# Twelve-layer latent transformer on eight cores: Softplus' logarithm ahead of the exponentials, wider weighing of 32 heads, fold parts and zero products moved

### What does this kernel compute?

```python
# L0_attn (a0): gated recurrence; Softplus of a constant vector
alpha = jnp.exp(-C * jax.nn.softplus(forget_lambda) * jax.nn.sigmoid(recurrence_gate))
# L1_attn (a1): 32 heads of 2 dims, mask of the 3 most similar tokens
attn = jax.nn.softmax(heads(q) @ heads(k) / sqrt(2) + mask); ao = attn @ heads(v)
# L2_ffn (f2): 16 experts of 176, top 6, and a shared expert
body = lambda acc, e: acc + c_e[:, None] * _swiglu(x, w13_e, w2_e)
# L3_xattn (x3): 16 heads on a latent context of 257 keys
q_r  = ((x @ Wq) @ w_kc_q) @ W_qr;  k_r = kv_rope @ W_kr     # per head
out  = (softmax(q_r @ k_r.T) @ kv_rope) @ w_kc_kv.T @ Wo
# L3_ffn (q3): BitNet-like layer on quantised activations and weights
x = x + _L0_xattn_ref(_layernorm(x), ctx_512, ...)   # x0, then a0, f0, x1, a1, f1, x2, m2, f2, x3, a3, q3
```

### What was edited?

- x0: DVE's start of Softplus moves into the layer norm; Exp and Ln of it on ScalarE both run before the attention's exponentials, as does the load of the Tanh table; half of the copies that spread the values moves between the two exponentials.
- a1: each weighing product of the 32 heads streams its 8 columns of values eight times, into 64 columns; a later product overwrites what isn't its own.
- x0 and a3: one and two products of zeros between the transposes of the two halves.
- f2: fold unit 7 is done after the first expert's turn in the loop and before its transposes, not after the second.
- x3: late 9 of the fold moves behind the transposes of the layer norm; the scores of both first groups precede the last half of the queries; ScalarE's copies follow.
- q3: the residual's normalisation on VectorE moves behind the copy of the turned activations.

```diff
--- before.py
+++ after.py
@@ -121,7 +121,7 @@
         g.spreads += self.spread
         self.spreads = g.spreads
 
-    def vector(self, v):
+    def vector(self, v, between=None):
         g, s, k = self.g, self.s, self.k
         if self.after:
             v.wait_ge(*self.after)
@@ -132,6 +132,8 @@
         if self.spread:
             v.tensor_scalar(g.ln_ve[:, :], g.ln_mv[:, 1:2], 1e-5, None, ALU.add).then_inc(s["aggr"], 1)
             v.tensor_scalar(self.xn[:, :], self.src, g.ln_mv[:, 0:1], None, ALU.subtract).then_inc(s["normed"], 1)
+            if between is not None:
+                between(v)
             if self.in_psum:
                 v.tensor_copy(g.X[:, :], self.src).then_inc(g.s["added"], 1)
             v.wait_ge(s["laid"], self.spreads)
@@ -347,11 +349,12 @@
 
         pe.wait_ge(self.s["p_kept"], self.first + h + 1)
         V, n = 4 * self.HD, self.PW // P
+        times = 8 if self.late else 1
         for b in range(BT):
             for c in range(n):
                 k = h * n + c
-                mm = pe.matmul(self.g.PS[b * S:(b + 1) * S, 2 if h else 5, c * V:(c + 1) * V], self.PT[:, k, b * S:(b + 1) * S],
-                               self.Vbd[:, b, k * V:(k + 1) * V], start=True, stop=True)
+                mm = pe.matmul(self.g.PS[b * S:(b + 1) * S, 2 if h else 5, c * V:(c + times) * V], self.PT[:, k, b * S:(b + 1) * S],
+                               self.Vbd[:, b, k * V:(k + 1) * V].unsqueeze(1).to_broadcast([P, times, V]), start=True, stop=True)
         mm.then_inc(self.s["weighed"], 1)
 
     def tensor(self, pe):
@@ -398,6 +401,8 @@
             g.folds["x3"].early_tensor(pe, 4, "down")
         if r == 1:
             g.folds["x3"].early_tensor(pe, 2, "down")
+        if self.by_part:
+            g.warm(pe, 1 if r == 0 else 2, self.kbank)
         self.turn_tensor(pe, 1)
         if r == 2:
             g.carry(pe, self.total, self.kept)
@@ -428,22 +433,34 @@
             g.preload(a, ACT.Exp)
         if r == 2:
             g.folds["x3"].unit_scalar(a, 3, "early")
+        if self.r == 0:
+            g.a0.softplus_scalar(a)
         if self.ln:
             self.ln.scalar(a)
+        if self.r == 0:
+            g.a0.log_scalar(a)
         if not self.late:
             a.wait_ge(s["queries"], r + 1)
             a.activation(self.qT.rearrange("p f n -> p (f n)"), g.PS[0:R, self.qbank, 0:FC * P], ACT.Copy,
                          scale=self.scale).then_inc(s["q_kept"], 1)
-        if self.by_part:
-            a.wait_ge(s["values"], 2 * r + 1)
-            for u in range(4):
+        if self.r == 0:
+            g.preload(a, ACT.Tanh)
+
+        def spread_values(first):
+            for u in (first, first + 1):
                 ins = a.activation(self.Vbd[:, 0:2, :].rearrange("p b (c r e) -> p (b c) r e", r=4, e=self.HD)[:, :, u, :],
                                    g.PS[:, self.vbanks[0], 0:self.A // 2].rearrange("p (g e) -> p g e", e=self.HD),
                                    ACT.Identity, scale=g.vmask[:, u:u + 1])
-            ins.then_inc(s["v_spread"], 1)
-        if self.r == 0:
-            g.a0.softplus_scalar(a)
+            return ins
+
+        if self.by_part:
+            a.wait_ge(s["values"], 2 * r + 1)
+            ins = spread_values(0)
+            if r:
+                spread_values(2).then_inc(s["v_spread"], 1)
         for h in range(2):
+            if r == 0 and h == 1:
+                spread_values(2).then_inc(s["v_spread"], 1)
             a.wait_ge(s["shifted"], self.first + h + 1)
             part = self.sc[:, h * self.PW:(h + 1) * self.PW]
             a.activation(part, part, ACT.Exp).then_inc(s["exped"], 1)
@@ -454,15 +471,12 @@
             a.wait_ge(s["turned"], self.first + h + 1)
             a.activation(self.PT[:, h * n:(h + 1) * n, :].rearrange("p c n -> p (c n)"), self.psT[h],
                          ACT.Copy).then_inc(s["p_kept"], 1)
-        if self.r == 0:
-            g.a0.log_scalar(a)
         if r == 2:
             g.folds["x3"].unit_scalar(a, 4, "early")
         for m in range(FC):
             a.wait_ge(s["o_turned"], self.o_parts + m + 1)
             a.activation(self.aoT[:, m, :], g.PS[0:R, 1 + 2 * m, 0:P], ACT.Copy).then_inc(s["o_kept"], 1)
         if self.r == 0:
-            g.preload(a, ACT.Tanh)
             g.f0.prepare_scalar(a, 0)
 
     def spread_keys(self, v, batches):
@@ -496,11 +510,9 @@
     def vector(self, v):
         g, s, r, R, FC, NH = self.g, self.s, self.r, self.R, self.FC, self.NH
         if self.ln:
-            self.ln.vector(v)
+            self.ln.vector(v, g.a0.softplus_start if self.r == 0 else None)
         if self.by_part:
             self.spread_keys(v, range(BT))
-        if self.r == 0:
-            g.a0.softplus_start(v)
         sc3 = self.sc.rearrange("p (h s) -> p h s", s=S)
         HP, AP, c0 = NH // 2, self.A // 2, self.chain
         heads = [slice(h * HP, (h + 1) * HP) for h in range(2)]
@@ -1025,7 +1037,9 @@
         else:
             g.context.turn_tensor(pe, 0)
         self.ln.tensor(pe)
-        if self.rope is not None:
+        if self.rope is None:
+            self.fold.late_tensor(pe, 9)
+        else:
             g.context.last_tensor(pe)
         self.ln.wait(pe)
         if self.rope is not None:
@@ -1131,12 +1145,11 @@
             pe.wait_ge(self.fold.s["kept"], self.fold.step["late", 5] + 1)
             queries(0, 0)
             queries(0, 2).then_inc(s["cq"], 1)
-            self.fold.late_tensor(pe, 9)
-            scores(0)
             self.fold.wait(pe)
             queries(1, 0)
+            scores(0)
+            scores(1)
             queries(1, 2).then_inc(s["cq"], 1)
-            scores(1)
 
         def turn(w):
             pe.wait_ge(s["scaled"], U + w + 1)
@@ -1249,10 +1262,9 @@
                 a.activation(g.QT[:, :, 4 * k:4 * k + 4, :].rearrange("d b n s -> d n b s"),
                              g.PS[:, 4 + k, :].rearrange("d (n b s) -> d n b s", n=4, b=BT), ACT.Copy).then_inc(s["qt"], 1)
 
+            self.fold.unit_scalar(a, 9, "late")
             keep_query(0)
-            self.fold.unit_scalar(a, 9, "late")
             exps(0)
-            keep_query(1)
 
         def keep(w):
             a.wait_ge(s["tr"], U + w + 1)
@@ -1268,6 +1280,8 @@
                          g.PS[:, 6 + pr % 2, 0:2 * P].rearrange("p (b n s) -> p b n s", b=2, n=4), ACT.Copy).then_inc(s["cte"], 1)
 
         exps(1)
+        if self.rope is None:
+            keep_query(1)
         for w in range(8):
             if w == 1 and self.rope is not None:
                 keep_query(3)
@@ -1597,6 +1611,9 @@
         for n in range(self.N):
             if n + 1 < self.N:
                 gate_up(n + 1)
+            if self.name == "f2" and n == 0:
+                fold.early_tensor(pe, 7, "join")
+                fold.late_tensor(pe, 7)
             if not self.direct:
                 turn(n)
             if n >= 1:
@@ -1605,9 +1622,6 @@
                 pe.wait_ge(g.fold["kept"], g.folded)
                 g.x2.keys_tensor(pe)
                 g.x2.values_tensor(pe, (0,))
-            if self.name == "f2" and n == 1:
-                fold.early_tensor(pe, 7, "join")
-                fold.late_tensor(pe, 7)
             if self.name == "f2" and n == 2:
                 fold.early_tensor(pe, 8)
             if self.name == "f1" and n == 4:
@@ -1648,12 +1662,12 @@
         for n in range(self.N):
             if n + 1 < self.N:
                 silu(n + 1)
+            if self.name == "f2" and n == 0:
+                fold.unit_scalar(a, 7)
             if not self.direct:
                 keep(n)
             if self.name == "f1" and n in (1, 2, 3):
                 g.q3.magnitudes(a, n - 1)
-            if self.name == "f2" and n == 1:
-                fold.unit_scalar(a, 7)
             if self.name == "f2" and n == 2:
                 fold.unit_scalar(a, 8, "early")
 
@@ -2025,11 +2039,11 @@
         link(v.tensor_scalar(h[:, :], h[:, :], hs[:, 1:2], MAGIC, ALU.mult, ALU.add))
         v.tensor_scalar(self.hq[:, :], h[:, :], -MAGIC, QB, ALU.add, ALU.min).then_inc(s["quantised"], 1)
         link(v.tensor_scalar(hs[:, 2:3], hs[:, 0:1], ws[:, 0, 0:1], None, ALU.mult))
-        v.wait_ge(g.ln["rstd"], ln.k + 1)
-        v.tensor_scalar(self.xn[:, :], ln.src, g.ln_mv[:, 0:1], g.ln_rs[:, 0:1], ALU.subtract, ALU.mult).then_inc(s["residual"], 1)
         v.wait_ge(s["turned"], 1)
         v.tensor_scalar(self.qT[:, :, :].rearrange("p c n -> p (c n)"), g.PS[:, 4, :].bitcast(BF16)[:, 0:D], -QB, None,
                         ALU.max).then_inc(s["turned_kept"], 1)
+        v.wait_ge(g.ln["rstd"], ln.k + 1)
+        v.tensor_scalar(self.xn[:, :], ln.src, g.ln_mv[:, 0:1], g.ln_rs[:, 0:1], ALU.subtract, ALU.mult).then_inc(s["residual"], 1)
         v.wait_ge(s["residual"], 1)
         v.tensor_tensor(g.X[:, :], ln.src, self.xn[:, :], ALU.add).then_inc(g.s["added"], 1)
         halves = [slice(half * 512, (half + 1) * 512) for half in range(2)]
```

### What did one profiled run look like?

The page is one execution under the profiler, slowest core; times in us unless marked ns, Lnnn a source line. Parts: engine busy times, 40 slices in busy tenths (PEclk is TensorE's granted clock), DMA queues, the critical chain, the costliest instruction groups (busy, mean ns, idle before and its releaser), DMA issues.

```text
span 300.9 us, 5451 instructions; the slowest of 8 cores (293.7 to 300.9 us)
## 1 busy us (share of the span) xinstructions
PE 280.9 (93%) x2134; PEld 208.0 (69%) x2134; DVE 157.6 (52%) x390; ACT 117.3 (39%) x294; POOL 31.9 (11%) x48
## 2 busy tenths in 40 slices
PE   8989899999999998999999989989999988998895
PEld 4466497996667426899999756865777876775432
DVE  2646743478771787521163443249764126725575
ACT  2369423225781743314411232524322337732410
POOL 1353960000000300000000000110000000000010
PEclk9979999999999999689999999999999999999899
DMA  6999943279000699859999955625689200000000
GB/s 139 310 318 322 311 144 124 80 167 289 28 0 2 207 288 284 349 165 276 288 326 320 312 206 195 204 73 181 201 238 282 94 2 0 3 0 3 2 0 17
DMA packets 18843, 50.79 MB, mean 169 GB/s; under 512 B 2878, under 2 KB 4898, under 8 KB 18210
## 3 DMA queue, kind: packets, MB, share of 16 engines
q1 hardware_dynamic: 18578, 50.28, 54.2%
q10 hardware_dynamic: 240, 0.16, 0.4%
HBM read 50.30 MB, written 0.13 MB: 168 GB/s over the span
## 4 chain that ended last, share of the span: by engine, by line
PE 75%; DVE 12%; ACT 4%; issue 3%; POOL 3%; DMA 2%; SPq 0%; DVEq 0%; ACTq 0%
PE PS L533 32%; PE PS L1589 4%; PE PS L1164 3%; PE PS L1170 3%; PE PS L1093 3%; PE PS L1056 2%; PE PS L2095 2%; PE PS L1150 2%; DMA w_x0q<-in_w_x0q 2%; PE PS L422 2%; PE PS L1397 2%; PE PS L2088 2%; PE PS L334 1%; PE PS L702 1%; PE PS L960 1%
## 5 line engine op out<-in xcount | busy, mean ns | idle before, releaser
L533 PE MATMUL PS<-xnT,ring_stream 128*128 128x128 f32 x320 | 40.1, 288 | 0.0
L533 PEld LDWEIGHTS PS<-xnT,ring_stream 128*128 128x128 f32 x320 | 39.2, 203 | 0.3
L1635 ACT ACTIVATE f_sg<-PS 128x352 f32<-128x352 f32 (+1 forms) x17 | 8.9, 526 | 39.8 <-PE PS L533 32.9
L152 POOL TENSOR_TENSOR ln_rstd<-ln_var_eps,consts 128x1 f32<-128x1 f32 x11 | 6.1, 555 | 172.5 <-DVE ln_var_eps L133 172.5
L533 PE MATMUL PS<-ring_stream,xnT 128*128 128x352 f32 x72 | 22.9, 461 | 0.0
L2095 PE MATMUL PS<-zeros 128*128 128x512 bf16 x58 | 18.0, 440 | 1.7 <-DVE zeros L2304 1.2
L533 PEld LDWEIGHTS PS<-ring_stream,xnT 128*128 128x128 f32 x72 | 13.4, 190 | 6.0
L1289 DVE TENSOR_REDUCE la_nmx<-PS 128x2 f32<-128x514 f32 x16 | 11.1, 691 | 10.7 <-PE PS L1093 10.7
L1713 DVE SCALAR_TENSOR_TENSOR X<-PS,f_p,X 128x256 f32<-128x256 f32 x8 | 3.9, 484 | 24.2 <-PE PS L533 24.2
L1211 ACT ACTIVATE la_P<-PS,la_nmx 128x257 f32<-128x257 f32 x32 | 14.8, 473 | 1.8 <-DVE la_nmx L1289 1.8
L533 PE MATMUL PS<-ring_stream,at_PT 128*128 128x256 f32 x64 | 14.8, 380 | 0.0
(11 more groups left out here) (332 smaller groups left out, 559.8 us busy)
## 6 DMA issues: line engine op xcount, KB each, us to landing
ring_stream<-in_f1stream SPq DMA_DIRECT2D x24, 512.0 KB, 8.2
ring_stream<-in_f2stream SPq DMA_DIRECT2D x18, 352.0 KB, 4.4
ring_stream<-in_x1wide SPq DMA_DIRECT2D x8, 448.0 KB, 3.5
ring_stream<-in_f2stream SPq DMA_DIRECT2D x9, 384.0 KB, 4.3
ring_fold<-in_x3down SPq DMA_DIRECT2D x8, 320.0 KB, 7.0
ring_wide<-in_x3wide SPq DMA_DIRECT2D x8, 320.0 KB, 4.8
ring_fold<-in_x3narrow SPq DMA_DIRECT2D x8, 288.0 KB, 7.8
ring_stream<-in_f0stream SPq DMA_DIRECT2D x4, 512.0 KB, 16.7
```

The source lines that it names most:

```text
L533: mm = pe.matmul(out, lhsT, rhs, start=(n == 0), stop=(n == len(pairs) - 1))
L1635: a.activation(self.sg[:, n % 2, 0:W], g.PS[:, n % 2, 0:W], ACT.Silu).then_inc(s["silu"], 1)
```

### How fast was the old version?

| | before |
|---|---|
| time, median of 3 | 301.97 us |
| time of the profiled execution | 302.68 us |
| its span on the slowest core | 300.9 us |
| spans of the 8 cores | 293.7 to 300.9 us |
| mean granted clock of the 8 cores | 0.971 to 0.994 |
| TensorE busy | 280.9 us (93%) |
| VectorE, ScalarE, GpSimd busy | 157.6, 117.3, 31.9 us |
| chain that ended last, by engine | PE 75%, DVE 12%, ACT 4%, issue 3%, POOL 3%, DMA 2% |

### What happened to the run time?

Run time went down by 1.5%.

The kernel after takes 297.39 us (median of 10 runs, 295.71 to 298.66) against 301.67 us before (10 runs), 0.9852 of it with a 95% interval of 0.9828 to 0.9876: 4.3 us faster. Its profiled execution took 298.19 us, with a span of 296.4 us on the slowest core, again core 2; the spans of the 8 cores are 290.7 to 296.4 us (293.7 to 300.9 before).

A forecast was written before the change was run, and what follows sets the result against it. Taken as bound by one chain through TensorE and its waits for VectorE and ScalarE, without transfers; -1.7 - 1.0 - 0.4 - 0.5 - 1.3 - 0.4 = -5.3 us gave 296.7 us, range 293.3 to 300.4.

The forecast's parts named there:

- The clock behind a1: Start of f1 after a1: denser 64-column weighing keeps TensorE at 2.4 GHz, net -3.0 us, weighed a little over one half, -1.7.
- The price of the width: a1's weighing: 64 records with 64 instead of 8 columns cost 31 instead of 24 ns each, 0.4 us more.
- x0: First 16-head attention: table load moves to idle time, -0.5 us; zero products and shorter stop keep clock, -1.0 of 1.7.
- Latent attention x3: Fold's eight records (0.84 us) move into the norm's 0.70 us wait, second scores no longer behind all queries: -1.3 us.
- f2: Second expert layer: fold work enters a TensorE wait of 0.51 us, -0.4 us.
- The end: Last 16-head attention, a3: zero products fill waits and hold the clock, -0.4 of 1.7 us; q3's reordering 0.
- The bad case of 302.8 us: Clock falls later, weighing costs 0.4 us, fold work awaits weights, second table load delays exponentials 1 us; slower: chance 0.06.

### Why the prediction's time held while its largest term did not

**Main cause.** The kernel became 4.3 us faster (301.67 to 297.39 us, ratio 0.9852, 0.9828 to 0.9876) because work was put into waits of TensorE in two late layers and because the clock no longer falls at the end; the change named first in it, the wider weighing, is not shown to have any part. With everything but the wider weighing the kernel took 297.22 us, 0.9886 of before on its chip, 3.4 us; with the wider weighing alone 300.65 us against 300.67. Three parts are seen in the traces: 0.80 us in the expert layer f2, 1.33 us in the latent attention x3, and 1.0 to 1.1 us from a3's projection to q3's first gate product on cores whose clock fell there before. Their sum of about 3.1 us meets the 3.4. With the old order in f2 and x3 put back alone both stretches were the old ones again, on all 8 cores.

**The clock behind a1 (forecast -1.7 us, the largest term): the step that failed.** The prediction weighed what a fall of the clock costs with the chance that the width prevents it, for one core. The mechanism is real: on the two chips that ran f1 at full clock, 7 of 16 profiled cores fell with 64 columns and 14 of 16 with 8. A core that is spared takes 86.3 us from a1's mask to f2's router, where one that fell with 8 columns took 87.9 to 89.6. But the time is that of the slowest of 8 cores, and 3 or 4 of 8 still fell. On those the width takes away only the longest falls and costs its 0.8 us, so that the worst stretch was 89.4 us with it and 89.6 without. In ten executions of the kernel before with the wide weighing alone, the slowest core had more clock (0.976 or 0.977 in nine of them, where before it was 0.970 or 0.971 in 13 of 15) and the same span, 298.85 us in the median against 298.9. The cost of a fall was also put a little too high: at 0.57 over 8 us it was to lose 3.4 us, and the stretch grew by 2.5 to 3.1 us on eight of 16 cores and by 4.1 on six.

**The price of the width (forecast 0.4 us): mis-sized.** 64 records took 2.37 us instead of 1.56, so 37 ns each and 0.8 us more. The 31 ns of the forecast are 1.00 us over 32 records of x0's weighing, and this 1.00 us holds a pause of 0.31 us between its two halves of 16 records. Nor is it a rate of that shape: in a3 of the same trace 32 records of it take 0.69 us, 22 ns each.

```profile
281.76 0.69 PE L353 MATMUL PS<-at_Vbd,at_PT 128*32 128x64 f32 x32
```

Why a1's records are the slower ones isn't shown. The Trainium skill, "TensorE: Matmul & The Clock Gate", section "Wait — 56ns, not 53.3ns?", states that start to start never drops below about 25 ns however few the columns. The 8-column records, at 24.4 ns each over 1.56 us, lie near that, and the 22 ns of a3 lie below it with 64 columns, so here the measurement decides.

**x0 (forecast -0.5 us for the table load and -1.0 for the clock): nothing came.** The load of 1.28 us did move into idle time and left the chain. But x0's projection then waits for a transfer that lands at 14.5 to 15.5 us: on the slowest core TensorE idles 1.54 us for it until 15.52. It isn't even the projection's own: its weights landed at 12.2 to 12.9 us, but they share a semaphore with two matrices of the next layer, a0, of which the last sets the start. With x0 put back as it was, f0's first product started at 31.3 us in the median of the cores, and at 30.8, 31.4 and 31.7 in three kernels with the new x0 on the same chip. The prediction said that transfers aren't on the chain there; it read this off core 2 of before, whose projection started at 17.95 us, because that core alone ran the first 14 us at half pace (its 8 query records took 2.08 us, those of core 5 1.06). Other cores of the same profile show the transfer: it ended the wait on five of the eight. Core 0 of the kernel before, timeline of ScalarE and of TensorE:

```profile
12.43 1.28 ACT L612 ACT_TABLE_LOAD   x1
...
13.84 0.42 ACT L463 ACTIVATE at_aoT<-PS 128x128 f32<-128x128 f32 x2
```

```profile
15.21 1.57 PE L422 MATMUL PS<-w_x0o,at_aoT 128*128 128x256 f32 x4 [1.51 <-DMA w_a0in<-in_w_a0in]
```

With the load in its old place ScalarE is done at 14.26 us, 0.9 us before the transfer. The Trainium skill, "ScalarE: Activation LUTs", section "What ACT_TABLE_LOAD costs", gives about 1283 ns for a load; the trace agrees with 1.28 us. The clock in x0 and a0 didn't change either: of the 56 profiled cores with the new x0, 11 took over 17.5 us from the projection to f0's first product, and 8 of 32 with the old one.

**Latent attention x3 (forecast -1.3 us): right.** The fold's 0.84 us fill the norm's wait of 0.70, and the second group's scores start ahead of the last 8 of the 32 query records, so that softmax begins while those still run: the wait of 1.08 us before the first transposes goes, and one of 0.33 appears ahead of the third group's scores. From x3's first query to a3's first key product it is 28.66 us instead of 29.99 on every core, and 29.99 again with the old order put back alone.

**f2 (forecast -0.4 us): right in kind, half of what came.** From f2's router to x3's first query it is 0.80 us less on every core. The wait of 0.51 us is filled, and the first transposes behind it take 0.34 us on the chain instead of 0.55, now that TensorE comes to them without a pause.

**The end (forecast -0.4 us of 1.7, and 0 for q3's reordering): 1.0 us.** The fall didn't cost the 1.7 us read from the clock: a3's projection to q3's gate product took 6.2 to 6.3 us with it and 5.37 without, in the old order. The fall there is gone from every core of every profiled kernel that has the zero products, 56 of 56; without them and with the old x3 it came on 14 of 24, and without them but with the new x3 on 1 of 8. So the zeros suffice, and by that one profile x3's denser order nearly does; which of them acts in the kernel after isn't separated, as either alone does. The reordering in q3 gives 0.15 us once the clock holds (5.37 to 5.22 us), and none on the one core that fell with it (6.28 us).

**What stays open.** The kernel after stands at 0.9852 of before and the one without the width at 0.9886, on different chips; the intervals overlap. The only pair timed on one chip says 0.9921 with and 0.9900 without, on a chip that limits the clock in f1, also with overlap. So the width, beside the other parts, is worth between a small gain and a small loss, and the last 0.9 us of the 4.3 are not assigned. The predicted 296.7 us came within 0.7 us of the measured time partly by luck: terms of 3.2 us (1.7, 0.5 and 1.0) didn't come, f2, x3 and the end gave 3.1 us instead of 2.1, and the rest is the part that isn't assigned. The bad case of 302.8 us doesn't add up either: its named terms, 0.4 and 1.0 us on 301.97, make 303.4.

### What carries over to other kernels?

When the time is that of the slowest of several cores, read the row in question on all of them: the slowest core of one profile had a private reason for its late projection and hid the transfer that bounds the others. A remedy that works on some cores in some executions is worth little until it works on all; a wait filled by order is worth the same on each (0.80 and 1.33 us here, to 0.03 us). Before moving work off the chain, find what would end the same wait next, and whether a semaphore shared by several transfers makes it later than need be. Before taking a cost per record from a group of records, look for a pause inside it.

### What did the runs show of the hardware that was not expected?

The same kernel before took 300.7, 301.7, 307.5 and 320.2 us on the chips of this study. In the profiles of the slowest chip the granted clock through f1 is 0.81 of full, on a busy TensorE and on all 8 cores, where it is 1.00 in the first profiles. The Trainium skill, "TensorE: Matmul & The Clock Gate", section "Seeing it yourself", describes a third level of 13/16 by a peak-current limit once three cores of a die run dense products; 0.81 agrees with it, and what the runs add is that not every chip shows it with the same kernel and data.

The clock falls without long idle time: ahead of the fall TensorE of core 2 is busy 7.10 of the 8 us from 115 to 123 us in the kernel before, and 7.14 of those from 113 to 121 us, about the same work, in the kernel after, at a granted clock of 1.00, most of it with thin records; and the outcome differs from core to core with the same instructions.
